# Decoder layer on one core: both cross-attention score passes as two row tiles of 64 partitions, with new queue orders

## The diff under test

The 16 heads are laid out as two row tiles. Partitions 0 to 63 hold one half of the heads, partitions 64 to 127 the other, each with 48 rows of halves, a mask row and a row of maxima. A matmul of a score pass contracts 49 or 50 rows of one tile, and the two tiles write two PSUM banks in turn. k_stack loses its second copy, and neither stack is zeroed. A stack is filled by 8, 6 and 2 transfers where it was 7, 4 and 1. `h_scores` issues a pair of tiles where the call covers both, and a single tile otherwise; each then waits for its own bank or banks. The queues of all five engines are ordered anew in the loop, in the first fronts and in the last batches. The scatters of GpSimd in the last batches are spread by waits on exponentials and on gate/up products, and the weights of the second expert slot are requested earlier. The diff, cut:

```diff
-        Q_ROWS, MASK_ROW, MAX_ROW = 2 * HD, 6 * HD, 6 * HD + 1
-        k_stack = ab("k_stack", [P, 2, 2, HJ, S], F16)
+        TILE, MASK_ROW, MAX_ROW = 64, 3 * HD, 3 * HD + 1
+        k_stack = ab("k_stack", [P, 2, HJ, S], F16)
...
-        K_STACKS, Q_STACKS = 7, 4
+        K_STACKS, Q_STACKS, MAX_STACKS = 8, 6, 2
...
+            def tile_rows(stack, half, at, p, done):
+
+                for o in (0, TILE):
+                    sp.dma_start(stack[o + at:o + at + HD, p], half[o:o + TILE].rearrange("p c q -> p (c q)")
+                                 ).then_inc(done[p], 16)
...
             def stack_max(s, p):
                 sp.wait_ge(nmt_sb, s + 1)
-                sp.dma_start(q_stack[MAX_ROW:MAX_ROW + 2, p], nmax_t[:]).then_inc(max_stacked[p], 16)
+                for r in range(2):
+                    sp.dma_start(q_stack[TILE * r + MAX_ROW:TILE * r + MAX_ROW + 1, p], nmax_t[HJ * r:HJ * r + HJ]
+                                 ).then_inc(max_stacked[p], 16)
...
-            act.wait_ge(ones_set, 1)
-            for p in range(2):
-                nc.scalar.activation(k_stack[:, p].rearrange("p r j q -> p (r j q)").bitcast(F32),
-                                     ones[:, 0:1].to_broadcast([P, HJ * S]), ACT.Copy, scale=0.0).then_inc(k_zeroed, 1)
...
             def iteration(b, p, h, c, t, s, f, n):
                 if f:
+                    f_xnt(b + 2)
                     f_ctxt(b + 2, p, h + 1)
-                    f_xnt(b + 2)
+                    split_hi(b + 2, 0, p, h + 2)
+                    f_q1(b + 2)
+                if c:
+                    t_ont(b - 1)
+                if f:
+                    f_k(b + 2, 1 - p, h + p + 1)
+                    split_hi(b + 2, 1, p, h + 2)
                 if t:
                     h_exp(b, 0, 0)
                     h_exp(b, 0, 1)
-                if c:
-                    t_ont(b - 1)
-                if f:
-                    split_hi(b + 2, 0, p, h + 2)
-                    f_q1(b + 2)
-                    f_k(b + 2, 1 - p, h + p + 1)
+                if f:
+                    f_probs(b + 2)
+                    f_v1(b + 2)
                 if t:
                     h_exp(b, 1, 0)
                     h_exp(b, 1, 1)
                 if f:
-                    split_hi(b + 2, 1, p, h + 2)
-                    f_probs(b + 2)
+                    f_probs_t(b + 2)
+                    split_hi(b + 2, 2, p, h + 2)
                 if t:
                     h_exp(b, 2, 0)
                     h_exp(b, 2, 1)
-                if f:
-                    f_v1(b + 2)
-                    f_probs_t(b + 2)
+                    h_out(b, p, 0)
+                if c:
+                    t_xn3t(b - 1)
                 if t:
-                    h_out(b, p, 0)
                     h_exp(b, 3, 0)
                     h_exp(b, 3, 1)
-                if f:
-                    split_hi(b + 2, 2, p, h + 2)
-                if t:
                     h_exp(b, 4, 0)
                     h_exp(b, 4, 1)
                     h_out(b, p, 1)
                     h_exp(b, 5, 0)
                 if c:
-                    t_xn3t(b - 1)
+                    t_gate(b - 1)
                 if t:
                     h_exp(b, 5, 1)
+                if f:
+                    f_xn2t(b + 2)
+                if t:
                     h_exp(b, 6, 0)
                     h_exp(b, 6, 1)
-                if c:
-                    t_gate(b - 1)
-                if t:
                     h_out(b, p, 2)
                     h_exp(b, 7, 0)
                     h_exp(b, 7, 1)
                 if f:
-                    f_xn2t(b + 2)
                     f_v2(b + 2, p)
                 if t:
                     h_out(b, p, 3)
+                if f:
+                    f_q(b + 2, 1 - p, h + p + 1)
                 if s:
                     h_max(b + 1)
-                if f:
-                    f_q(b + 2, 1 - p, h + p + 1)
...
             def h_max(s, n0, n1):
                 for n in range(n0, n1):
                     vec.wait_ge(s_ps, 16 * s + n + 1)
-                    nc.vector.tensor_reduce(nmax[:, n // HJ, :, n % HJ],
-                                            s_ring[n % 2][:].rearrange("p (r k) -> p r k", r=2),
+                    qt, j, r = n // HJ, n % HJ // 2 * 2, n % 2
+                    nc.vector.tensor_reduce(nmax[:, qt, r, j:j + 2],
+                                            s_ring[r][:].rearrange("p (j k) -> p j k", j=2),
                                             AX.X, ALU.max, negate=True).then_inc(smax, 1)
...
-            def query_zero():
-                nc.vector.memset(q_stack[:], 0.0).then_inc(q_zeroed, 1)
...
             def h_scores(s, p, u, n0, n1):
-
-                for n in range(n0, n1):
-                    qt, j = n // HJ, n % HJ
+                n = n0
+                while n < n1:
+                    qt, j, r0 = n // HJ, n % HJ // 2 * 2, n % 2
+                    halves = 2 if r0 == 0 and n + 1 < n1 else 1
                     later = not isinstance(s, int)
                     if n == 0:
                         pe.wait_ge(k_stacked[p], 16 * K_STACKS * (u + 1))
                         pe.wait_ge(q_stacked[p], 16 * Q_STACKS * (u + 1))
+                        if later or 1 < s < B - 1:
+                            pe.wait_ge(on_sb, 2 * s - 3)
+                        elif s > 0:
+                            pe.wait_ge(nmt_sb, s)
+                    if n + halves >= 2 and n < 2 and (later or s > 1):
+                        pe.wait_ge(on_sb, 2 * s - 2)
                     if n >= 2:
-                        pe.wait_ge(smax, 16 * s + n - 1)
-                    elif n == 0 and (later or 1 < s < B - 1):
-                        pe.wait_ge(on_sb, 2 * s - 3)
-                    elif n == 0 and s > 0:
-                        pe.wait_ge(nmt_sb, s)
-                    elif n == 1 and (later or s > 1):
-                        pe.wait_ge(on_sb, 2 * s - 2)
-                    for r in range(2):
-                        o = nc.tensor.matmul(s_ring[n % 2][:, r * S:(r + 1) * S],
-                                             q_stack[:, p, j, qt * P:(qt + 1) * P], k_stack[:, p, r, j],
-                                             start=True, stop=True)
-                    o.then_inc(s_ps, 1)
+                        pe.wait_ge(smax, 16 * s + n - 2 + halves)
+                    for jj in range(2):
+                        for r in range(r0, r0 + halves):
+                            rows = slice(TILE * r, TILE * r + MAX_ROW)
+                            o = nc.tensor.matmul(s_ring[r][:, jj * S:(jj + 1) * S],
+                                                 q_stack[rows, p, j + jj, qt * P:(qt + 1) * P], k_stack[rows, p, j + jj],
+                                                 start=True, stop=True)
+                            if jj == 1:
+                                o.then_inc(s_ps, 1)
+                    n += halves
 
             def h_max(s):
                 pe.wait_ge(smax, 16 * s + 16)
...
                     o = transpose(s_ring[0][0:H, qt * P:(qt + 1) * P], nmax[:, qt].rearrange("p r j -> p (r j)"))
                 o.then_inc(nmt_ps, 1)
 
-            def h_scores_t(b, p, g, r):
+            def h_scores_t(b, p, g, r0, r1):
                 jp, kt = g // 2, g % 2
                 if g >= 1:
-                    pe.wait_ge(exp_sb, 16 * b + 2 * g + r - 1)
-                elif r == 1 and isinstance(b, int) and b == 0:
+                    pe.wait_ge(exp_sb, 16 * b + 2 * g + r1 - 2)
+                elif isinstance(b, int) and b == 0:
                     pe.wait_ge(qlo_sb, 2)
                 for jj in range(2):
-                    o = nc.tensor.matmul(t_ring[r][:, jj * S:(jj + 1) * S],
-                                         k_stack[:, p, r, 2 * jp + jj, kt * P:(kt + 1) * P],
-                                         q_stack[:, p, 2 * jp + jj], start=True, stop=True)
-                o.then_inc(st_ps, 1)
+                    for r in range(r0, r1):
+                        rows = slice(TILE * r, TILE * r + MAX_ROW + 1)
+                        o = nc.tensor.matmul(t_ring[r][:, jj * S:(jj + 1) * S],
+                                             k_stack[rows, p, 2 * jp + jj, kt * P:(kt + 1) * P],
+                                             q_stack[rows, p, 2 * jp + jj], start=True, stop=True)
+                        if jj == 1:
+                            o.then_inc(st_ps, 1)
...
             def iteration(b, p, h, c, t, s, f, n):
                 q = 1 - p
+                if f:
+                    f_xnt(b + 2)
                 if c:
                     t_half(b - 1, q, 0, s_ring[0])
-                if f:
-                    f_xnt(b + 2)
-                if c:
                     t_half(b - 1, q, 1, s_ring[1])
                 if f:
+                    f_q1(b + 2)
                     f_k(b + 2)
+                    f_q1_rest(b + 2)
+                if c:
+                    t_ont(b - 1)
+                if f:
```

(193 more changed lines are left out.)

247 lines of the change are left out of this document (125 added, 122 removed).

## What the kernel has to compute

```python
def _L0_attn_ref(x, W_qk, W_v, alibi_slope):          # one head of 256
    scores = einsum('bqe,bke->bqk', x @ W_qk, x) * SCALE + (kpos - qpos) * alibi_slope[0]
    attn = softmax(where(causal, scores, -inf), axis=-1)
    return einsum('bqk,bkd->bqd', attn, x @ W_v.T)
def _L0_xattn_ref(Q, K, V, mask, wq, wk, wv, wfc):    # H = 16 heads of D = 16
    q, k, v = (split_heads(t @ w.T) for t, w in ((Q, wq), (K, wk), (V, wv)))
    scores = einsum('bhqd,bhkd->bhqk', q, k) / sqrt(D)
    scores = where(mask[:, None, None, :], -inf, scores)
    out = einsum('bhqk,bhkd->bhqd', softmax(scores, axis=-1), v)
    return merge_heads(out) @ wfc.T
def _L0_ffn_ref(x, w_gate, w_gate_up, w_down):        # E = 8 experts, top 2, F = 1024
    gate_probs = normalised top-2 of softmax(x @ w_gate)
    g, u = split(einsum('bsd,edh->ebsh', x, w_gate_up), 2)
    return einsum('bse,ebsd->bsd', gate_probs, einsum('ebsf,efd->ebsd', silu(g) * u, w_down))
x = x + _L0_attn_ref(_layernorm(x), ...)
x = x + _L0_xattn_ref(_layernorm(x), ctx_1024, ctx_1024, mask, ...)
x = x + _L0_ffn_ref(_layernorm(x), ...)
```

## Baseline

| | |
|---|---|
| median of the runs | 1104.03 us |
| profiled execution, its own time | 1104.48 us |
| its span in the trace | 1102.5 us |
| TensorE (PE) busy | 1041.8 us, 94% of the span |
| VectorE, ScalarE, GpSimd busy | 666.3, 653.8, 523.0 us |
| mean granted TensorE clock | 0.99 of full speed |

### Profiler output for the unedited kernel

How to read it: one execution, slowest core, us unless ns; L and a number is a source line. 1 busy time by engine, 2 the same in 40 slices (tenths; PEclk the granted TensorE clock), 3 DMA queues, 4 the chain that set the end, 5 groups by cost and what they waited for, 6 DMA issues and landing times.

```text
span 1102.5 us, 36848 instructions
## 1 busy us (share of the span) xinstructions
PE 1041.8 (94%) x12742; PEld 884.4 (80%) x12742; DVE 666.3 (60%) x2153; ACT 653.8 (59%) x1439; POOL 523.0 (47%) x563
## 2 busy tenths in 40 slices
PE   3789999999999999879999999999999999999996
PEld 2457677777777777448899999999999999999996
DVE  5667788888888887854564444444444444444443
ACT  6588888888888988654434343444344344334332
POOL 4756677777777777432253332323323323323322
PEclk9899999999999999999999999999999999999998
DMA  5654666666656663395122451294221211238211
GB/s 181 233 182 164 170 177 176 171 182 180 181 182 182 183 183 108 107 314 215 40 37 41 143 152 29 41 392 119 32 35 29 33 33 29 36 102 298 40 29 20
DMA packets 91943, 142.76 MB, mean 129 GB/s; under 512 B 21232, under 2 KB 69808, under 8 KB 88560
## 3 DMA queue, kind: packets, MB, share of 16 engines
q1 hardware_dynamic: 76062, 122.96, 35.1%
q0 software_dynamic: 15808, 19.09, 10.2%
q10 hardware_dynamic: 18, 0.01, 0.0%
HBM read 268.13 MB, written 43.47 MB: 283 GB/s over the span
## 4 chain that ended last, share of the span: by engine, by line
PE 83%; DVE 6%; SPq 3%; ACT 3%; issue 2%; DMA 2%; POOL 1%; DVEq 0%; ACTq 0%; POOLq 0%
PE front L2281 17%; PE t_ring L2281 17%; PE s_ring L2299 8%; PE pv L2299 8%; PE pv L1996 5%; PE s_ring L1963 5%; PE t_ring L1981 5%; PE front L1838 4%; PE s_ring L1825 2%; PE front L1847 2%; PE front L1896 2%; PE tail L1847 2%; DVE nmax L1258 2%; PE tail L1825 1%; PE front L1825 1%
## 5 line engine op out<-in xcount | busy, mean ns | idle before, releaser
L787 POOL DMA_INDIRECT out<-y_sb,place_i x71 | 112.7, 1587 | 318.2 <-DVE y_sb L1735 126.0
L2281 PE MATMUL front<-rows_hi,wgu_sb 128*128 128x128 f16 x2272 | 213.6, 220 | 1.6 <-DVE rows_lo L1710 1.6
L2281 PE MATMUL t_ring<-rows_hi,wgu_sb 128*128 128x128 f16 x2272 | 214.8, 220 | 0.0
L1258 DVE TENSOR_REDUCE nmax<-s_ring 128x2 f32<-128x512 f32 x256 | 167.5, 682 | 53.2 <-PE s_ring L1963 52.1
L2281 PE MATMUL t_ring<-rows_lo,wgu_sb 128*128 128x128 f16 x1136 | 198.8, 220 | 0.0
L2281 PE MATMUL front<-rows_lo,wgu_sb 128*128 128x128 f16 x1136 | 197.7, 220 | 0.0
L2281 PEld LDWEIGHTS front<-rows_hi,wgu_sb 128*128 128x128 f16 x2272 | 180.4, 98 | 4.1 <-DVE rows_lo L1710 2.1
L2281 PEld LDWEIGHTS t_ring<-rows_hi,wgu_sb 128*128 128x128 f16 x2272 | 181.3, 98 | 1.6
L928 ACT ACTIVATE probs_t<-t_ring,mask_bias 128x512 f32<-128x512 f32 x256 | 166.9, 704 | 23.2 <-PE t_ring L1981 21.5
L1118 ACT ACTIVATE silu_g<-t_ring 128x256 f32<-128x256 f32 x142 | 54.5, 384 | 168.0 <-PE t_ring L2281 168.0
L1766 DVE SCALAR_TENSOR_TENSOR act_t<-t_ring,silu_g 128x256 f32<-128x256 f32 x142 | 60.3, 424 | 152.2 <-ACT silu_g L1118 152.2
(11 more groups left out here) (248 smaller groups left out, 2100.3 us busy)
## 6 DMA issues: line engine op xcount, KB each, us to landing
wgu_sb<-gu_split SPq DMA_DIRECT2D x71, 2048.0 KB
wd_sb<-down_split SPq DMA_DIRECT2D x71, 1024.0 KB
w_piece<-in_w_gu SPq DMA_DIRECT2D x32, 512.0 KB, 6.1
gu_split<-w_halves SPq DMA_DIRECT2D x32, 512.0 KB, 3.8
w_piece<-in_w_down SPq DMA_DIRECT2D x16, 512.0 KB, 7.5
down_split<-w_halves SPq DMA_DIRECT2D x16, 512.0 KB, 5.0
x_in<-in_x SPq DMA_DIRECT2D x16, 256.0 KB, 4.1
ctx_in<-in_ctx_t_in SPq DMA_DIRECT2D x16, 256.0 KB
```

The lines of the kernel that those rows point to most:

```text
L787: nc.gpsimd.indirect_dma_start(out=out, out_offset=bass.IndirectOffsetOnAxis(ap=place_i[:, j:j + 1], axis=0), in_=y_sb[:, j], in_offset=No ...
L1258: nc.vector.tensor_reduce(nmax[:, n // HJ, :, n % HJ], s_ring[n % 2][:].rearrange("p (r k) -> p r k", r=2), AX.X, ALU.max, negate=True).th ...
L2281: o = nc.tensor.matmul(gu_ring[f][:, part * SLOT:(part + 1) * SLOT], wgu_sb[j][:, w, at:at + P], r[:, j % 2, c], start=(i == 0), stop=(i = ...
```

## Measured

Run time went up by 2.5%.

The change made the kernel slower: 1131.93 us (median of 9 runs, 1129.46 to 1139.54) against 1106.51 us for the kernel before (10 runs), ratio 1.0247, 95% interval 1.0219 to 1.0275. The runs of the changed kernel lie in two groups, near 1130 and near 1139 us; the profiled execution is of the upper one, with 1139.02 us of its own time and a span of 1137.3 us.

A forecast was written before the change was run, and what follows sets the result against it. TensorE was taken to bound the attention part, ScalarE next: batches of 26.2 us instead of 27.87 save 25 us over 15 intervals, the dropped zeroing some 3, the last batches about nothing. Predicted: 1076 us, between 1055 and 1098.

The forecast's parts named there:

- the first one: Attention part: TensorE sets the pace, ScalarE next at 25.1 us a batch; a batch of 26.2 us, 1.6 to 1.7 less.
- The saving on the score matmuls: Attention batch: 64 score matmuls, about two thirds issued as pairs, each saving 43 to 55 ns; 1.8 to 2.6 us a batch.
- that on TensorE: Attention batch: the score matmuls' saving comes off TensorE's busy time, from about 27.4 us to 25.2.
- The waits by pairing: Attention steps, rival: lock-stepped pairs make ScalarE wait 0.4 us at 8 steps, 28.3 us a batch, 1111 us; slower: 0.08.
- The new order: Attention loop: the new orders try to fill the small holes that pairs open with other work; no cost of their own given.
- The start: Prologue: the zeroing of the stacks goes, which gives some 3 us.
- The last batches: End of the attention part: the new last batches give about nothing.

## Review

### Why the prediction was wrong

The prediction was 1076 us (1055 to 1098); the measured time is 1131.93.

**The main cause: the transfers that fill the stacks.** The step that failed is the first one: that TensorE sets the pace of the attention part and that ScalarE, at 25.1 us a batch, comes next, so that a batch shrinks by 1.6 to 1.7 us. It took busy shares for limits and put the new transfers at nothing. Cutting the stacks (the buffers from which the scores are computed) in two tiles made 16 transfers of 12, issued one after the other on one queue at about 0.6 us each. They lie in a loop: the last transposed product of a batch frees the stacks, the issue takes 10.87 us, landing and the start of the next scores 2.01 us, and TensorE 16.19 us to the last transposed product again. In the kernel before, this loop had less than a microsecond of slack; now it sets the time of a batch, at 29.07 us instead of 28.13. Two runs show it from both sides. The kernel before with nothing changed but 16 transfers (those of q and of the maxima split in two) took 1148.08 us and 30.02 us a batch. The changed kernel with 12 transfers (the low halves of k and q refilled for the first two batches only) took 1116.73 us and 28.36 us a batch, which gives back 15.2 of the 25.4 us lost.

The Trainium skill says in "Trainium Kernel Development and Optimization", Key Constraints, that issuing DMAs from several engines at once only saves the sequencer's issue time. Here that issue time is the very thing on the path, by the 10.87 us of the trace. Whether a second queue would help was not tried.

**The saving on the score matmuls was right, that on TensorE was not.** The prediction said 1.8 to 2.6 us a batch off the score matmuls (two thirds of 64 at its 43 to 55 ns are 1.8 to 2.3), and TensorE's busy time from 27.4 to 25.2. In one batch of the trace before, the 64 of them take 7.72 us, after it 5.77: 1.95 us. But TensorE's busy time in the loop went only from 27.70 to 27.17 us a batch, for the other matmuls grew by 1.4. The prediction left out that each change between tiled and untiled matmuls costs 0.1 us. There are 30 changes a batch where there were 16; 14 at 0.1 us are 1.4 us, by that estimate all of it. With 12 transfers and the tiles undone (all 128 partitions contracted), a batch took 28.75 us instead of 28.36: the tiles are worth 0.39 us a batch where 1.7 us of matmul time were saved.

The Trainium skill, "TensorEngine Tiling (Array Packing)", Tiling Modes, states that changing the tiling mode drains TensorE. The trace agrees in that a change costs time: two matmuls of one row tile take 0.32 us to the next start, two untiled ones between untiled ones 0.22.

**The waits by pairing.** The prediction named a rival: pairs without a spare bank make ScalarE wait 0.4 us at each of 8 steps, 28.3 us a batch and 1111 us in all. Its direction came true, its mechanism did not. With 12 transfers and the two tiles issued one after the other, a batch took 28.22 us against 28.36 in pairs. Pairing costs 0.14 us a batch net, not 3.2.

**The new order.** The prediction took it as neutral. With 12 transfers and full-height matmuls, which brings back the old kind of matmul in the new order, a batch took 28.75 us against 28.13 before. TensorE's busy time there is nearly that of before (27.87 us against 27.70), and it is idle for 0.88 us instead of 0.43. So the rest of the change, the order first of all, costs about 0.6 us a batch. How much of it is the order, how much the pairs (0.14 us above) and how much the new layout is not shown: the order was never changed alone.

**The start.** The prediction gave 3 us back for the zeroing that went. In the trace before, neither zeroing stands in the chain of waits: ScalarE zeroed k_stack until 5.8 us, while the chain was in a load that landed at 12.1, and VectorE zeroed q_stack from 16.6 to 18.4, while the chain was in TensorE's projections and ScalarE. So the trace shows nothing to give back. The first maxima were complete at 59.2 us before and between 60.9 and 66.0 us in the kernels with the change and without an added zeroing. Single tiles in the first scores changed the total by 1.0 us, less than its runs scatter (1127.06 to 1134.03). What makes the start 2 to 7 us later is not settled, and part of it differs from one execution to the next (61.6 and 66.0 us with the same start). In the execution with 66.0 TensorE was at a granted clock of 0.87 in the first 60 us instead of 0.91, and at 0.87 instead of 1.00 in the next 60.

**The last batches.** The prediction said about nothing. The last interval took 30.8 us instead of 24.4 (27.9 with 12 transfers). TensorE stood still for 4.07 us in it, because the maxima of the batch before were issued behind six transfers into k_stack. Then it was granted 0.50, which is the 1.2 GHz level, from 485 to 490 us, 0.81 and 0.87 in the next two stretches of 5 us, and 0.50 again from 500 us on (windows after):

```profile
480.00:485.00 5.00, 1.07 (x8) 0.86 (x8) 4.59 (x26) 0.36 (x2) 1.91 (x2) 1.00 0.26 80
485.00:490.00 5.00, 3.82 (x17) 1.66 (x18) 1.62 (x9) 2.93 (x5) 1.45 (x2) 0.50 0.38 128
500.00:520.00 20.00, 13.77 (x87) 6.63 (x86) 10.16 (x44) 6.77 (x13) 1.04 (x1) 0.50 0.85 304
520.00:525.00 5.00, 4.92 (x32) 1.96 (x33) 0.00 (x0) 3.51 (x8) 2.02 (x2) 0.50 0.95 351
```

Behind it the last maxima took 6.8 us from their issue to the first product that needs them, 3.3 before, because 2 MB of the second expert's weights and the first one's down weights had been requested ahead. With those requests put back, 4.5 us were measured, and 1126.94 us in total, 5.0 less than the changed kernel, a difference that the scatter of the runs does not make certain.

### What to carry to other kernels

When no engine is at its limit, follow one buffer round its loop, from the last reader that frees it over issue, landing and first reader to the last reader again, and add it up; a kernel "bound" by TensorE, busy for 98% of its loop as here, can have such a loop less than a microsecond behind. Count what a new layout does to the number of transfers before what it does to the matmuls. Row tiles pay in long runs: at 0.1 us a change between tiled and untiled, a run of two matmuls took 0.32 us instead of 0.22 and loses, one of four 0.32 instead of 0.44, and one of eight 0.55 instead of 0.87. Count these changes in the new order before counting the saving.

### What the runs showed of the hardware that was not expected

- The price of a transfer on SyncE's queue hardly follows its bytes: 0.60 us for 128 KB and 0.59 for 64 KB between SBUF buffers, 0.68 for the 8 KB of the maxima and 1.03 for a mask row. Splitting the q_lo transfer at equal bytes doubled its price, from 0.60 to 1.23 us; splitting the mask row took it from 1.03 to 1.56.
- Row tiles do run side by side in full: eight score matmuls of 256 columns on alternate tiles took 0.55 us with one switch in it, about half of the 0.87 us at full height.
- The granted clock differed where only the height of the score matmuls did: between 475 and 490 us, in the last batches, TensorE was granted 0.52 with tiles and 1.00 with the same order and transfers at full height, and the last interval took 27.9 us against 24.1. In the 5 us before, TensorE had been busy for 3.15 us at 1.00 with tiles, and for 4.26 us at 0.66 at full height. This is one execution of each, and what made the clock fall is not shown. The windows of the two kernels, tiles first:

```profile
475.00:490.00 15.00, 13.32 (x88) 5.59 (x84) 10.26 (x36) 6.10 (x12) 1.04 (x1) 0.52 0.85 307
```

```profile
475.00:490.00 15.00, 11.72 (x115) 6.51 (x112) 13.24 (x30) 9.00 (x17) 2.16 (x3) 1.00 0.45 139
```
